# Bias rows packed into one tile, the identity loaded first, and a new order in the first stage of a macaron block on eight cores

### Which function is being tuned?

```python
def ternary_linear(x, w):
    alpha = mean(abs(w))
    w_t = sign(w) * (abs(w) > 0.5 * alpha)
    rms = sqrt(sum(x * x, -1)) / sqrt(d)
    return (x / (rms + 1e-8)) @ w_t.T
def outer_ffn(x):
    return ternary_linear(gelu(ternary_linear(x, w_up)), w_down)

x = x + 0.5 * outer_ffn(layernorm(x))
a = layernorm(x)
for i in range(8):
    Q, K, V = fmap(a @ Wq[i] + bq[i]), fmap(a @ Wk[i] + bk[i]), a @ Wv[i] + bv[i]
    Z = 1 / (Q * sum(K, tokens) + 1e-6)
    a = ln(gelu((Q * sum(K * V, tokens) * Z) @ Wo[i] + bo[i]) + a) * ln1_s[i] + ln1_b[i]
    a = ln(gelu(gelu(a @ W1[i] + b1[i]) @ W2[i] + b2[i]) + a) * ln2_s[i] + ln2_b[i]
x = x + a
x = x + 0.5 * outer_ffn(layernorm(x))
```

### What was edited?

The four biases of eight layers become 32 rows of one block of 128 columns, with a copy of the rows on partitions 32 to 63, and the matrix `sel` gets 32 columns. The splitting into a high and a low part moves from GpSimd (three operations on up to 512 columns) to VectorE (two operations on 128 columns), which waits for the bias loads itself. The identity is issued first on ScalarE's DMA queue and no longer second on SyncE's. The sum of `w_up`'s sizes is taken from the turned weights, so that one ScalarE pass over them (`abs_up`) is gone. In the first stage chain 0's z goes to VectorE, and chain 1's statistics stand ahead of chain 0's reciprocal. In the last stage chain 1's averages and standard deviations are taken half by half. Some `keep_warm` matmuls are left out.

```diff
-ROW_K, ROW_Q, ROW_O, ROW_F = range(4)
-LO_ROW = 32
+ROW_K, ROW_Q, ROW_O, ROW_F = (LAYERS * k for k in range(4))
+BIAS_ROWS = 4 * LAYERS
+LO_ROW = BIAS_ROWS
...
-        m.bias_in = sb("bias_in", [4, P])
-        m.bias = sb("bias", [4, P], F32R)
+        m.bias_in = sb("bias_in", [P])
+        m.bias = sb("bias", [1, P], F32R)
...
# SyncE
     load_x(0)
-    sp.dma_start(m.ident[:, :], d.ident).then_inc(s.ident_loaded, DMA)
     load_x(1)
     sp.wait_ge(s.consts, BIAS_CLEARED)
     for k, v in d.rows:
         for row in (0, LO_ROW):
-            sp.dma_start(m.bias_in[row:row + LAYERS, k, :], v).then_inc(s.bias_loaded, DMA)
+            sp.dma_start(m.bias_in[row + k:row + k + LAYERS, :], v).then_inc(s.bias_loaded, DMA)
# TensorE
+    def select(row, l, width):
+        return m.sel[:, row + l:row + l + 1].broadcast_to([P, width])
-        pe.matmul(m.ps_k[c][:, K_COLS], m.bias[:, ROW_K, :], m.sel[:, l:l + 1].broadcast_to([P, SEQ]), start=True, stop=False,
+        pe.matmul(m.ps_k[c][:, K_COLS], m.bias[:, 0, :], select(ROW_K, l, SEQ), start=True, stop=False,
...
     ones_set()
-    keep_warm(m.ps_h[0], 1, 10)
+    keep_warm(m.ps_h[0], 1, 8)
     prepare_raw(0)
+    keep_warm(m.ps_h[0], 1, 2)
     prepare_total(0)
+    prepare_raw(1)
+    keep_warm(m.ps_h[0], 1, 1)
+    turn(fin, 0)
     keep_warm(m.ps_h[0], 1, 2)
-    prepare_raw(1)
-    keep_warm(m.ps_h[0], 1, 4)
-    turn(fin, 0)
+    outer_up(fin, 0)
     prepare_total(1)
-    keep_warm(m.ps_h[0], 1, 1)
-    outer_up(fin, 0)
-    keep_warm(m.ps_k[0], 0, 2)
+    keep_warm(m.ps_k[0], 0, 1)
     turn(fin, 1)
-    prepare_par()
     keep_warm(m.ps_k[0], 0, 1)
     outer_up(fin, 1)
+    prepare_par()
# ScalarE
+        act.dma_start(m.ident[:, :], d.ident).then_inc(s.ident_loaded, DMA)
         act.dma_start(m.raw_tern[:, 0, :].rearrange("p (c d) -> p c d", c=FC),
...
-        act.wait_ge((s.up_loaded, s.raw_turned)[w], (DMA, 2)[w])
-        act.activation(m.abs_terms[:, w, :], (m.raw_tern[:, 0, :], m.ps_h[1][:, FF:2 * FF])[w], ACT.Abs,
+        act.wait_ge(s.raw_turned, w + 1)
+        act.activation(m.abs_terms[:, w, :], m.ps_h[1][:, w * FF:(w + 1) * FF], ACT.Abs,
...
     abs_sums(0)
-    abs_up()
     signs(0)
-    normal(fin, 0)
+    z_hi(fin, 0)
     abs_sums(1)
-    z_hi(fin, 0)
     signs(1)
# VectorE
+    def bias_high():
+        dve.wait_ge(s.bias_loaded, 8 * DMA)
+        dve.wait_ge(s.one_rows, 2)
+        dve.tensor_scalar(m.bias[:, 0, :], m.bias_in[:, :], m.plus_one[:, 0:1], None, ALU.add).then_inc(s.bias_high, 1)
+    def bias_low():
+        lo = slice(LO_ROW, LO_ROW + BIAS_ROWS)
+        dve.wait_ge(s.bias_high, 1)
+        dve.scalar_tensor_tensor(m.bias[lo, 0, :], m.bias_in[lo, :], m.plus_one[lo, 0:1], m.bias[lo, 0, :].bitcast(F32),
+                                 ALU.add, ALU.subtract).then_inc(s.bias_ready, 1)
...
     outer_stats(fin, 0)
     outer_means(fin, 0)
+    outer_stats(fin, 1)
     denominator(fin, 0)
     alpha(fin, 0)
-    shift(fin, 0)
-    outer_stats(fin, 1)
+    outer_z(fin, 0)
     outer_means(fin, 1)
     thresholds(0)
     ternary(0)
     z_lo(fin, 0)
     denominator(fin, 1)
     alpha(fin, 1)
     outer_z(fin, 1)
+    bias_high()
     thresholds(1)
+    bias_low()
     ternary(1)
...
     denominator(fout, 0)
     alpha(fout, 0)
+    leave_means_half(1, 0)
     outer_z(fout, 0)
     leave_stats_half(1, 1)
-    for j in range(BLK):
-        leave_means_half(1, j)
+    leave_means_half(1, 1)
# GpSimd
-        pool.memset(m.bias_in[:, :, :], 0.0).then_inc(s.consts, 1)
+        pool.memset(m.bias_in[:, :], 0.0).then_inc(s.consts, 1)
+        pool.memset(m.plus_one[:, :], 0.0)
...
+        for row in (0, LO_ROW):
+            pool.memset(m.plus_one[row:row + 2 * LAYERS, :], 1.0).then_inc(s.one_rows, 1)
...
-    bias_rows()
...
     sd(fout, 0)
-    sd(fout, 1)
+    for j in range(BLK):
+        leave_sd_half(j)
```

More of the change, by code:

```diff
@@ L39 @@
 NPAR = B1 + FC * LAYERS
-ROW_K, ROW_Q, ROW_O, ROW_F = range(4)
-LO_ROW = 32
+ROW_K, ROW_Q, ROW_O, ROW_F = (LAYERS * k for k in range(4))
+BIAS_ROWS = 4 * LAYERS
+LO_ROW = BIAS_ROWS
 STATS = 6
-DEN, ALPHA, SHIFT, MS, BETA = range(5)
+DEN, ALPHA, MS, BETA = range(4)
 MEAN, VAR, MEAN_AGAIN, VAR_EPS = range(4)
@@ L137, in macaron @@
         m.ones_r = sb("ones_r", [P], F32R)
-        m.zeros = sb("zeros", [4 * P])
+        m.zeros = sb("zeros", [1])
         m.eps = sb("eps", [1])
@@ L144, in macaron @@
         m.half_mean = sb("half_mean", [1])
-        m.sel = sb("sel", [LAYERS], F32R)
+        m.sel = sb("sel", [BIAS_ROWS], F32R)
         m.par_rows = sb("par_rows", [P])
         m.par = sb("par", [NPAR])
-        m.bias_in = sb("bias_in", [4, P])
-        m.bias = sb("bias", [4, P], F32R)
+        m.bias_in = sb("bias_in", [P])
+        m.plus_one = sb("plus_one", [1])
+        m.bias = sb("bias", [1, P], F32R)
         m.qkv = sb("qkv", [LAYERS, 3, P])
@@ L179, in macaron @@
         m.h = per_chain(sb, "h", [FC, SEQ])
-        m.scale = per_chain(sb, "scale", [5, BLK])
+        m.scale = per_chain(sb, "scale", [4, BLK])
         m.fst = per_chain(sb, "fst", [BLK, STATS + 3])
@@ L193, in macaron @@
         m.signs = sb("signs", [2, FF])
-        m.abs_up = sb("abs_up", [FF])
         m.abs_terms = sb("abs_terms", [2, FF])
@@ L211, in macaron @@
         s.consts = sem("consts")
+        s.one_rows = sem("one_rows")
         s.ln_eps = sem("ln_eps")
@@ L217, in macaron @@
         s.signs = sem("signs")
-        s.abs_up = sem("abs_up")
         s.ternary = sem("ternary")
@@ L221, in macaron @@
         s.par_kept = sem("par_kept")
-        s.bias_steps = sem("bias_steps")
+        s.bias_high = sem("bias_high")
         s.bias_ready = sem("bias_ready")
@@ L308, in outer_ffns @@
     OuterFfn.alpha = per_chain(sem, "ffn_alpha")
-    OuterFfn.shift = sem("ffn_shift")
     OuterFfn.z = per_chain(sem, "ffn_z")
@@ L436, in bias_k @@
             pe.wait_ge(s.y2[c], X_STEPS[c] * l)
-        pe.matmul(m.ps_k[c][:, K_COLS], m.bias[:, ROW_K, :], m.sel[:, l:l + 1].broadcast_to([P, SEQ]), start=True, stop=False,
+        pe.matmul(m.ps_k[c][:, K_COLS], m.bias[:, 0, :], select(ROW_K, l, SEQ), start=True, stop=False,
                   skip_group_check=c == 1)
-        pe.matmul(m.ps_h[c][:, Q_COLS], m.bias[:, ROW_Q, :], m.sel[:, l:l + 1].broadcast_to([P, SEQ]), start=True, stop=False,
+        pe.matmul(m.ps_h[c][:, Q_COLS], m.bias[:, 0, :], select(ROW_Q, l, SEQ), start=True, stop=False,
                   skip_group_check=c == 1)
@@ L501, in bias_o @@
         pe.wait_ge(s.phi_q[c], l + 1)
-        pe.matmul(blocks(m.ps_h[c][:, O_COLS]), m.sel[:, l:l + 1].broadcast_to([P, P]),
-                  m.bias[:, ROW_O:ROW_O + 1, :].broadcast_to([P, BLK, P]), start=True, stop=False)
+        pe.matmul(blocks(m.ps_h[c][:, O_COLS]), select(ROW_O, l, P),
+                  m.bias[:, :, :].broadcast_to([P, BLK, P]), start=True, stop=False)
     def proj_o(l, c):
@@ L575, in bias_ff @@
         if c == 0:
-            pe.matmul(blocks(m.ps_vo[c][:, V_COLS]), m.sel[:, l:l + 1].broadcast_to([P, P]),
-                      m.bias[:, ROW_F:ROW_F + 1, :].broadcast_to([P, BLK, P]), start=True, stop=False)
+            pe.matmul(blocks(m.ps_vo[c][:, V_COLS]), select(ROW_F, l, P),
+                      m.bias[:, :, :].broadcast_to([P, BLK, P]), start=True, stop=False)
         else:
             for home in down_homes(m, c):
-                pe.matmul(home, m.sel[:, l:l + 1].broadcast_to([P, P]), m.bias[:, ROW_F, :], start=True, stop=False)
+                pe.matmul(home, select(ROW_F, l, P), m.bias[:, 0, :], start=True, stop=False)
     def down(l, c, k):
@@ L628, in outer_up @@
                 pe.wait_ge(s.signs, 2)
-                pe.wait_ge(s.abs_up, 1)
         else:
@@ L793, in abs_sums @@
     def abs_sums(w):
-        act.wait_ge((s.up_loaded, s.raw_turned)[w], (DMA, 2)[w])
-        act.activation(m.abs_terms[:, w, :], (m.raw_tern[:, 0, :], m.ps_h[1][:, FF:2 * FF])[w], ACT.Abs,
+        act.wait_ge(s.raw_turned, w + 1)
+        act.activation(m.abs_terms[:, w, :], m.ps_h[1][:, w * FF:(w + 1) * FF], ACT.Abs,
                        accum_out=m.abs_row[:, w:w + 1]).then_inc(s.abs_sums, 1)
-    def abs_up():
-        act.wait_ge(s.raw_turned, 1)
-        act.activation(m.abs_up[:, :], m.ps_h[1][:, 0:FF], ACT.Abs).then_inc(s.abs_up, 1)
     def signs(w):
@@ L810, in ln_eps @@
         act.activation(m.ln_eps[:, :], m.zeros[:, 0:1], ACT.Ln, bias=m.eps[:, 0:1]).then_inc(s.ln_eps, 1)
-    def normal(F, c):
-        act.wait_ge(F.shift, 1)
-        for j in range(BLK):
-            last = act.activation(m.fz[c][:, j, :], m.x_tm[c][:, j, :], ACT.Identity, bias=m.scale[c][:, SHIFT, j:j + 1],
-                                  scale=m.scale[c][:, ALPHA, j:j + 1])
-        last.then_inc(F.z[c], 1)
     def exp_k(l, c):
@@ L1009, in ternary @@
     def ternary(w):
-        if w == 0:
-            dve.wait_ge(s.abs_up, 1)
         dve.wait_ge(s.thresholds, w + 1)
         dve.wait_ge(s.signs, w + 1)
```

(16 more changed lines are left out.)

### Where does the old version spend its time?

The page is one execution under the profiler, slowest core; times in us unless marked ns, Lnnn a source line. Parts: engine busy times, 40 slices in busy tenths (PEclk is TensorE's granted clock), DMA queues, the critical chain, the costliest instruction groups (busy, mean ns, idle before and its releaser), DMA issues.

```text
span 189.8 us, 3862 instructions; the slowest of 8 cores (188.3 to 189.8 us)
## 1 busy us (share of the span) xinstructions
PE 177.1 (93%) x1243; PEld 156.2 (82%) x1243; DVE 140.4 (74%) x560; ACT 139.4 (73%) x283; POOL 57.3 (30%) x126
## 2 busy tenths in 40 slices
PE   7879999999999999999999999999999999999992
PEld 7769888878887888788978897889798979898892
DVE  1498897679867885788578857985887588757873
ACT  3657388589858985898589858985898589856360
POOL 3552332233223322332223222322233223323311
PEclk9999999999999999999999999999999999999999
DMA  5266566564000000000000000000000000000002
GB/s 124 69 178 180 158 182 175 148 180 138 0 5 0 0 0 3 0 0 5 0 0 0 5 0 0 2 0 3 0 3 0 0 0 5 0 0 0 3 0 57
DMA packets 12195, 7.72 MB, mean 41 GB/s; under 512 B 1032, under 2 KB 11024, under 8 KB 12176
## 3 DMA queue, kind: packets, MB, share of 16 engines
q1 hardware_dynamic: 11504, 6.95, 13.2%
q10 hardware_dynamic: 672, 0.52, 1.3%
HBM read 7.21 MB, written 0.26 MB: 39 GB/s over the span
## 4 chain that ended last, share of the span: by engine, by line
PE 37%; DVE 15%; DMA 13%; ACT 13%; SPq 7%; issue 7%; POOL 5%; POOLq 0%; DVEq 0%; ACTq 0%
DMA w<-in_W 12%; PE ps_h L565 10%; PE ps_vo L590 7%; ACT L781 4%; PE ps_vo L601 3%; POOL rstd L1503 3%; PE ps_h L551 3%; PE ps_h L449 3%; PE ps_h L512 3%; ACT x_fm L907 2%; DVE vf L1105 2%; DVE y L1134 2%; SPq L355 2%; PE ps_h L522 2%; PE ps_k L601 2%
## 5 line engine op out<-in xcount | busy, mean ns | idle before, releaser
L781 ACT ACT_TABLE_LOAD x34 | 43.6, 1283 | 2.4 <-issue 1.8
L1503 POOL TENSOR_TENSOR rstd<-mv,minus_half 128x1 f32<-128x1 f32 x48 | 25.8, 548 | 52.5 <-DVE mv L1149 52.5
L882 ACT ACTIVATE h<-ps_h,par 128x256 f32<-128x256 f32 x64 | 26.9, 471 | 7.8 <-PE ps_h L565 3.9
L420 PE MATMUL ps_k<-ones 128*128 128x128 f32 x198 | 25.5, 277 | 0.0
L420 PEld LDWEIGHTS ps_k<-ones 128*128 128x128 f32 x198 | 23.5, 192 | 0.0
L565 PE MATMUL ps_h<-x_fm,w 128*128 128x256 f32 x96 | 23.4, 380 | 0.0
L1156 DVE TENSOR_SCALAR z<-y,mv,rstd 128x128 f32<-128x128 f32 x48 | 16.5, 344 | 4.4 <-POOL rstd L1503 3.0
L565 PEld LDWEIGHTS ps_h<-x_fm,w 128*128 128x128 f32 x96 | 17.0, 191 | 1.6
L590 PE MATMUL ps_vo<-w,h 128*128 128x128 f32 x128 | 17.1, 277 | 0.0
L590 PEld LDWEIGHTS ps_vo<-w,h 128*128 128x128 f32 x128 | 16.0, 195 | 1.3 <-issue 1.1
L1141 DVE BATCH_NORM_STATS2 st<-y 128x6 f32<-128x128 f32 x48 | 14.1, 294 | 0.8
(11 more groups left out here) (165 smaller groups left out, 433.0 us busy)
## 6 DMA issues: line engine op xcount, KB each, us to landing
w<-in_W SPq DMA_DIRECT2D x16, 256.0 KB, 3.4
qkv<-in_Wk SPq DMA_DIRECT2D x8, 64.0 KB, 3.0
qkv<-in_Wq SPq DMA_DIRECT2D x8, 64.0 KB, 2.7
qkv<-in_Wv SPq DMA_DIRECT2D x8, 64.0 KB, 2.6
wo<-in_Wo SPq DMA_DIRECT2D x8, 64.0 KB, 1.9
raw_tern<-in_w_up ACTq DMA_DIRECT2D x1, 256.0 KB, 3.5
x_tm<-in_x SPq DMA_DIRECT2D x2, 128.0 KB, 4.0
raw_tern<-in_w_down ACTq DMA_DIRECT2D x1, 256.0 KB, 5.3
```

The lines of the kernel that those rows point to most:

```text
L420: pe.matmul(ps[:, 2 * SEQ * bank:2 * SEQ * bank + P], m.ones[:, 0:P], m.ones[:, 0:P], start=True, stop=True)
L781: act.preload_act_table_set(name)
L882: act.activation(m.h[c][:, k, :], m.ps_h[c][:, k * SEQ:(k + 1) * SEQ], ACT.Gelu_apprx_tanh, bias=m.par[:, col:col + 1]).then_inc(s.gelu_h[ ...
L1503: pool.tensor_tensor(m.rstd[i][c][:, j:j + 1], m.mv[i][c][:, j, 1:2], m.minus_half[:, 0:1], ALU.pow).then_inc((s.rstd1, s.rstd2)[i][c], 1)
```

### How long did it take before?

| what | us |
|---|---|
| time before, median of 3 runs (lowest to highest) | 191.24 (191.03 to 192.22) |
| the profiled execution's own time | 191.66 |
| its span on the slowest core (all cores) | 189.8 (188.3 to 189.8) |
| TensorE busy in the span | 177.1 (93%) |
| VectorE busy | 140.4 (74%) |
| ScalarE busy | 139.4 (73%) |
| GpSimd busy | 57.3 (30%) |

### Faster or slower?

Slower: a run takes 1.2% more time than it did.

The changed kernel takes 193.87 us (median of 4 runs, 193.35 to 194.05) against 191.29 us for the kernel before. The ratio over all runs is 1.0122 (that of the two medians 1.0135), 95% interval 1.0082 to 1.0161: slower, where faster was forecast. The profiled execution took 193.35 us with a span of 191.6 us on its slowest core, core 6; the eight spans run from 188.7 to 191.6 us (188.3 to 189.8 before).

The account below looks back on a forecast made before the run. The first outer FFN, the first 20 us, was taken as a chain of waits with no engine full; 1.2 us from chain 1's z plus 1.2 from the start gave 191.24 - 2.4 = 188.8 us, likely 187.9 to 190.1.

Parts of the forecast that it names:

- The step that failed: First stage's start: identity and chain 1's rows come earlier, so first up-projection and chain 1's reciprocal start about 1.2 us earlier.
- The step on chain 1's z: First stage, VectorE: bias work off GpSimd ends the hindrance; both chains gain 1.5 us less 0.3 for new operations: 1.2 us.
- the 1.5 us read on one core: Chain 1's z on VectorE: two operations take 2.08 us under GpSimd's bias work, 0.60 in the last stage; about 1.5 gained.
- The last stage: Reordering there moves one pair of averages ahead of chain 0's z: 0.1 us either way.
- The way to a slower time that was named: First stage: eight bias loads land late, VectorE stands still 3 us or more before chain 1's ternary weights; about 193.5 us.
- the 5% for slower: Chance 0.05 of slower by over 1%, beside 0.68 faster by over 1% and 0.27 within 1%.

### Why was the prediction wrong?

The forecast was 188.8 us, 2.4 us faster; the measured time is 193.87 us, against 191.29 before. **The main cause is TensorE at half rate in the first stage.** The identity, put ahead of the ternary weight `w_up` in one DMA queue, let `w_up` land at 5.6 to 6.9 us. TensorE had finished its eight warm-up matmuls (ten before) by 4.9 us and stood idle for 0.7 to 2.15 us until it could turn `w_up`. In the profiled execution six of eight cores then worked at the lower rate: the four transposes of `w_down` took 0.91 to 1.09 us instead of 0.60, and on the slowest core the granted clock stood at 0.50 for 6 us. On three of the six the rate fell behind the gap; on the other three it had not risen before it (`w_up`'s own four transposes took 1.11 or 1.12 us). With six more warm-up matmuls in that gap and no other edit the kernel took 191.57 us: the loss against the kernel before shrank from 2.6 to 0.4 us (ratio to before 1.0014 instead of 1.0122), though the turn started later on average. With the identity put back alone it also took 191.57, and with the identity back and ten warm-ups 190.73. Half rate costs each core 1.2 to 2.2 us (14.8 to 15.8 us from the turn of `w_up` to the first layer, against 13.58 on the two undisturbed cores), and the metric takes the worst of eight.

The half rate is not all of it. With the turn of `w_down` at full rate on all cores the kernel with the identity first and fourteen warm-ups took 191.57 us, and the one with the identity back and ten took 190.73: 0.8 us stay. On the median core half a microsecond of it lies at the very end. In the four kernels with the identity in ScalarE's queue it is 3.3 to 3.7 us from the start of the last residual to the end of the span (medians of the cores 3.5 to 3.6), and the four stores take SyncE 2.34 or 2.35 us on every core; in the four with the identity in SyncE's queue it is 2.8 to 3.4 us (medians 2.9 to 3.1), and the stores take 2.08 to 2.10. Why the place of the first load changes the stores at the end is open. The rest is the later entry into the layers (at the latest 20.64 us against 20.06), from the late `w_up` or from the four more warm-ups; the two were not taken apart.

The Trainium skill ("TensorE: Matmul & The Clock Gate", What's actually happening) says "the default state is throttled, and activity releases the throttle." The traces agree: a warm-up pass takes about 0.21 us at the start and 0.11 us later, and on the three cores of the changed kernel where the engine had stood idle for 1.9 us and more the granted clock went from full to half.

**The step that failed: "both should come earlier. ... That lets the first up-projection ... start about 1.2 us earlier."** Identity and rows did come earlier. Chain 0's z ran at 6.36 us on the slowest core, as forecast, and was not turned before 10.07. In TensorE's order two turns of weights and a total (the sum of `w_up`'s sizes over all partitions) stand ahead of it, and all wait for `w_up`; the up-projection started at 11.21, not near 8.5. The sum moved one load forward and never asked which load that pushed back, though `w_up`'s sizes now hang on its turn too; and it had no term for TensorE's rate, though the change takes two of the ten matmuls out of the stretch ahead of that load. With the identity moved alone in the kernel before, the time rose by 0.8%: partly one core at half rate, partly the later chain on most of the others and the longer end on all. Nor does a run show a gain from the other moves at the start: with the identity back, ten warm-ups and all the rest of the change kept the kernel took 190.73 us, with the packed bias rows alone 190.53 on the same chip, and the intervals of their ratios to before overlap (0.9956 to 0.9979, and 0.9946 to 0.9974).

**The step on chain 1's z had the right mechanism and the wrong size.** The prediction put 1.2 us on taking the bias work off GpSimd. With the packed bias rows alone the kernel took 190.53 us, 0.75 us less than before. Chain 1's z fell to 0.60 or 0.61 us on every core, so GpSimd's work was what held it up. On six of the eight cores z itself had taken only 0.67 to 0.98 us; there the delay lay on the next operations, the ternary weights of `w_down` (1.05 to 1.65 us instead of 0.75) and the squares of the hidden row (1.44 or 1.45 instead of 0.68 on three cores). Added up, VectorE's operations there took 1.1 to 1.5 us longer on every core than the same ones with the packed rows, so the 1.5 us read on one core was the upper end and no outlier. What was mis-sized is the price of the move: the two new operations take 0.28 and 0.34 us and both stand ahead of the ternary weights in VectorE's order, while the sum took off 0.3 for the two together. From the start of z to the end of the squares the gain is 0.5 to 1.0 us on the eight cores, around the 0.75 measured. The Trainium skill ("SBUF — State Buffer", Who interferes with whom) describes ports that VectorE and GpSimd share and that one of them holds for a whole instruction; 2.08 against 0.60 us fits that, though no run here looks at ports.

**The last stage**, where a pair of averages moved ahead of chain 0's z, was put at 0.1 us either way; it gained 0.18 us (14.60 to 14.42).

**The way to a slower time that was named, VectorE standing still for the bias loads, did not occur**: the first bias operation ran at 12.40 us on the slowest core, straight behind z. The kernel got slower by a way that was not on the list, and the 5% for slower was far too little.

Not settled: whether eight instead of ten warm-ups matter with the identity first in the changed kernel, as ten were not run there, and why `w_up` took 4.4 to 5.6 us from issue to landing on the eight cores instead of 3.5 to 4.7. It is issued at 1.20 us instead of 0.72, stands behind 64 KB in its own queue, and chain 1's rows are issued half a microsecond earlier beside it; these were not taken apart.

### What carries over to other kernels?

Moving one load to the front moves others back: list every load of the first microseconds, who waits for each, and what stands behind that wait in its engine's order. Where matmuls that only keep TensorE running fill a wait, their number belongs to the landing time of a load, so a change of loads and a change of their count have to be costed together. On eight cores read a term from all of them, and over the operations behind it too: a delay that one core shows on one operation may lie on the next operation on another core. And one core at half rate sets the time.

### What did the runs show of the hardware?

The granted clock in the profile is not to be trusted for the first microseconds: it stood at 1.00 on cores 1, 3 and 4 of the changed kernel while four transposes took 1.09 to 1.12 us, and at 1.00 at the start of every run, the kernel before included, while a warm-up pass took 0.21 us against 0.11 later. The durations of equal matmuls are the surer sign.

The length of an idle gap did not decide the rate by itself: the rate held after 1.39 us on one core of the kernel with the identity back and ten warm-ups, and fell after 1.32 us on one core of the kernel with `w_up` ahead of the identity. After 0.74 us one core of the changed kernel was still at the rate at which it had started.

In the changed kernel the load that stands second in ScalarE's queue is the late one. With the identity first `w_up` landed at 5.6 to 6.9 us; with `w_up` first the identity, a quarter of its size, landed at 5.2 to 6.9.

GpSimd's work on the bias rows (a cast of 0.61 us and a subtraction of 1.25 to 1.61) slowed what VectorE did beside it, with a wide spread between the cores of one execution: z took up to 2.08 us instead of 0.60, the ternary weights up to 1.65 instead of 0.75, the squares 1.45 instead of 0.68.

A load at the start changed the stores at the end. With the identity issued by ScalarE the four stores took SyncE 2.34 or 2.35 us on all 32 cores of four kernels, with the identity issued by SyncE 2.08 to 2.10 us on all 32 of four others.
